# A graph layer on one core: nine gathered blocks to a list, an unrolled main stretch, and pack loads issued from ScalarE

## What was changed

The body gets nine blocks instead of eight (ten in three bodies), which makes 32 bodies, 30 lists and 291 blocks of what was 35 bodies, 33 lists and 280 blocks. The hardware loop over pairs of bodies is gone: all are written out, with constants for what were loop registers. The consuming steps are spread as (3, 1, 2, 1, 2, 1, 2, 2, 2) over the first nine blocks, where it was (3, 2, 2, 2, 1, 2, 2, 2) over eight. All loads of A packs for the lists are issued by ScalarE instead of SyncE: three at the end of the body before, the others at the start of a step. Source positions are loaded for block s + 8 in slot s, behind the slot's other loads, where it was block s + 7 ahead of them.

```diff
-    BODIES = 4
-    while BODIES * TILES * BLOCK + (BODIES - 2) * LIST < E:
+    BODIES = E // (BODY * BLOCK + LIST)
+    while True:
+        LISTS = BODIES - 2
+        STD = -(-(E - LISTS * LIST) // BLOCK)
+        if STD <= BODIES * BODY + BODY // 2:
+            break
         BODIES += 1
-    STD = BODIES * TILES
-    LISTS = BODIES - 2
+    SIZES = [BODY] * BODIES
+    for n in range(abs(STD - BODIES * BODY)):
+        SIZES[(n * (BODIES - 1)) % BODIES] += 1 if STD > BODIES * BODY else -1
+    STARTS = [sum(SIZES[0:k]) for k in range(BODIES)]
...
-            return ((-2, -1, 0), (1, 2), (3, 4), (5, 6), (7,), (8, 9), (10, 11), (12, 13))[i]
+            spread_out = ((-2, -1, 0), (1,), (2, 3), (4,), (5, 6), (7,), (8, 9), (10, 11), (12, 13))
...
-            for k in range(3):
-                body(k, k % 2, counts=True, consumes=k > 0, finishes=k > 1)
-            with eng.Fori(3, LISTS - 1, 2) as k:
-                body(k, 1, counts=True, consumes=True, finishes=True)
-                body(k + 1, 0, counts=True, consumes=True, finishes=True)
-            body(LISTS, 1, counts=False, consumes=True, finishes=True)
-            body(LISTS + 1, 0, counts=False, consumes=False, finishes=True)
+            for k in range(BODIES):
+                body(k, k % 2, counts=k < LISTS, consumes=0 < k <= LISTS, finishes=k > 1)
...
 # SyncE: open_list
-                load_pack(k, d, r, 0)
                 sp.wait_ge(slots_stored, (k + d) * (2 * DMA))
                 for q in range(4):
                     load_row(k, d, r, q)
-                for q in range(1, 3):
-                    load_pack(k, d, r, q)
...
 # SyncE: body
-                    if not beyond(s + ROWS_RING - 1, STD) and not (isinstance(s, int) and s == 0):
-                        load_src(s + ROWS_RING - 1, (i + ROWS_RING - 1) % ROWS_RING)
                     if not beyond(s + 3, STD):
...
+                    if not beyond(s + ROWS_RING, STD):
+                        load_src(s + ROWS_RING, s % ROWS_RING)
...
-                        if 3 <= j + 3 < PACKS:
-                            load_pack(k, 0, 1 - r, j + 3)
...
 # ScalarE: load_pack is the same function with act for sp
             def step_list(k, d, r, j):
+                if 3 <= j + 3 < PACKS:
+                    load_pack(k, d, r, j + 3)
...
 # ScalarE: body
+                    if k == 1 and i == 0:
+                        all_stored(act, A3_stored)
+                        for q in range(3):
+                            load_pack(1, 0, 0, q)
+                    hidden(s, s % ROWS_RING)
+                    if 0 < k < LISTS and i == SIZES[k] - 1:
+                        for q in range(3):
+                            load_pack(k, 1, r, q)
```

More of the change, by code:

```diff
@@ L22 @@
 DMA = 16
+BODY = 9
 LIST_TILES = 30
@@ L93, in gnn_kernel @@
     GROUPS = -(-BLOCKS // P)
-    BODIES = 4
-    while BODIES * TILES * BLOCK + (BODIES - 2) * LIST < E:
-        BODIES += 1
-    STD = BODIES * TILES
-    LISTS = BODIES - 2
+    BODIES = E // (BODY * BLOCK + LIST)
[4 more added lines that the diff above has]
+            break
+        BODIES += 1
+    SIZES = [BODY] * BODIES
+    for n in range(abs(STD - BODIES * BODY)):
+        SIZES[(n * (BODIES - 1)) % BODIES] += 1 if STD > BODIES * BODY else -1
+    STARTS = [sum(SIZES[0:k]) for k in range(BODIES)]
+    assert sum(SIZES) == STD and min(SIZES) >= 8
     LIST_BLOCK = STD
@@ L108, in gnn_kernel @@
     PADS = EDGE_TILES * P - E
-    assert CHUNKS % GROUP_CHUNKS == 0 and SLICES * SLICE == LIST_TILES and SLICES == TILES - 2 and ALL_BLOCKS <= GROUPS * P and STD <= BLOCKS
-    assert LAST_PACK == 2 and KINDS * WORDS + SLICE * KINDS <= 512 and LISTS % 2 == 1
+    assert CHUNKS % GROUP_CHUNKS == 0 and SLICES * SLICE == LIST_TILES and SLICES < BODY - 1 and ALL_BLOCKS <= GROUPS * P and STD <= BLOCKS
+    assert LAST_PACK == 2 and KINDS * WORDS + SLICE * KINDS <= 512
     PREP_LISTS = LISTS + 1
@@ L521, in steps_in @@
         def steps_in(k, i):
-            if isinstance(k, int) and not 0 < k <= LISTS:
+            spread_out = ((-2, -1, 0), (1,), (2, 3), (4,), (5, 6), (7,), (8, 9), (10, 11), (12, 13))
+            if not 0 < k <= LISTS or i >= len(spread_out):
                 return []
-            return ((-2, -1, 0), (1, 2), (3, 4), (5, 6), (7,), (8, 9), (10, 11), (12, 13))[i]
+            return spread_out[i]
         def main_stretch(eng, body):
-            for k in range(3):
-                body(k, k % 2, counts=True, consumes=k > 0, finishes=k > 1)
-            with eng.Fori(3, LISTS - 1, 2) as k:
-                body(k, 1, counts=True, consumes=True, finishes=True)
-                body(k + 1, 0, counts=True, consumes=True, finishes=True)
-            body(LISTS, 1, counts=False, consumes=True, finishes=True)
-            body(LISTS + 1, 0, counts=False, consumes=False, finishes=True)
+            for k in range(BODIES):
+                body(k, k % 2, counts=k < LISTS, consumes=0 < k <= LISTS, finishes=k > 1)
         def all_engines(eng, stretch, settle, nodes, general):
@@ L652, in load_row @@
                              ).then_inc(row_loaded[slot], DMA)
[L654 to L667, removed]
             def store_slots(k):
@@ L700, in body @@
             def body(k, r, counts, consumes, finishes):
-                for i in range(TILES):
-                    s = k * TILES + i
+                for i in range(SIZES[k]):
+                    s = STARTS[k] + i
                     hold(sp, z_ready, s)
@@ L710, in body @@
                         load_list(0)
-                    if not beyond(s + ROWS_RING - 1, STD) and not (isinstance(s, int) and s == 0):
-                        load_src(s + ROWS_RING - 1, (i + ROWS_RING - 1) % ROWS_RING)
                     if not beyond(s + 3, STD):
-                        load_meta(s + 3, (i + 3) % RING)
-                        load_at(s + 3, (i + 3) % RING)
-                        load_window(s + 3, (i + 3) % RING)
+                        load_meta(s + 3, (s + 3) % RING)
+                        load_at(s + 3, (s + 3) % RING)
+                        load_window(s + 3, (s + 3) % RING)
+                    if not beyond(s + ROWS_RING, STD):
+                        load_src(s + ROWS_RING, s % ROWS_RING)
                     if isinstance(k, int) and k == 0:
-                        for q in range(i * QUADS // TILES, (i + 1) * QUADS // TILES):
+                        for q in range(i * QUADS // SIZES[0], (i + 1) * QUADS // SIZES[0]):
                             if q == 0:
@@ L734, in body @@
                         store_slots(k)
-                    if i == 7 and counts and not (isinstance(k, int) and k == 0):
+                    if i == SIZES[k] - 1 and counts and not (isinstance(k, int) and k == 0):
                         open_list(k, 1, r)
@@ L1032, in hidden_slots, with load_pack @@
                 nc.scalar.activation(here, here, ACT.Relu).then_inc(slot_hidden, 1)
+            def load_pack(k, d, r, q):
+                hold(act, a_gathered, of_list(k, d, PACKS, user_before(r, q, 3) + 1))
+                slot = at_ring(r, q, 3)
+                if q < PACKS - 1:
+                    act.dma_start(a_pack[:, slot, :, :, :].rearrange("p c k d -> p c (k d)"),
+                                 A3_rows[:, 8 * q:8 * q + 8, :]).then_inc(pack_loaded[slot], DMA)
+                else:
+                    near = act.value_load(list_row[0:1, 1, bass.ds(k + (d - 1), 1)], min_val=0, max_val=NP - 2 * P)
+                    act.dma_start(a_pack[:, slot, 0:2, :, :].rearrange("p c k d -> p c (k d)"),
+                                 A3_rows[:, 8 * q:8 * q + 2, :]).then_inc(pack_loaded[slot], DMA)
+                    act.dma_start(a_pack[:, slot, 2:4, :, :].rearrange("p c k d -> p c (k d)"),
+                                 A3_tab[bass.ds(near, 2 * P), :].rearrange("(c p) k -> p c k", p=P)
+                                 ).then_inc(pack_loaded[slot], DMA)
             def step_list(k, d, r, j):
+                if 3 <= j + 3 < PACKS:
+                    load_pack(k, d, r, j + 3)
                 if 0 <= j - 1 < PACKS:
@@ L1048, in body @@
                     if not (isinstance(s, int) and s == 0):
-                        copy_sums(s - 1, (i - 1) % RING)
+                        copy_sums(s - 1, (s - 1) % RING)
                     todo = steps_in(k, i)
-                    hidden(s, i)
+                    if k == 1 and i == 0:
[6 more added lines that the diff above has]
+                            load_pack(k, 1, r, q)
                     for j in todo[:1]:
@@ L1060, in body @@
                     if not beyond(s + 2, STD):
-                        spread_one_hots(s + 2, (i + 2) % RING)
+                        spread_one_hots(s + 2, (s + 2) % RING)
                     if isinstance(k, int) and k == 0:
-                        for q in range(i * QUADS // TILES, (i + 1) * QUADS // TILES):
+                        for q in range(i * QUADS // SIZES[0], (i + 1) * QUADS // SIZES[0]):
```

(17 more changed lines are left out.)

## The computation

```python
def layer(x, edge_index, edge_attr, W1, b1, W2, b2):
    row, col = edge_index[0], edge_index[1]          # row = src, col = dst (sorted)
    combined = jnp.concatenate([x[row] * edge_attr[:, None], x[col]], axis=1)
    h = jax.nn.relu(combined @ W1 + b1)
    messages = h @ W2 + b2
    return jnp.zeros_like(x).at[col].add(messages)

x = _layernorm(x + layer(x, jnp.stack([src, dst]), edge_weight, W1, b1, W2, b2), axis=-1)
```

## Baseline

| | before |
|---|---|
| median of 3 runs | 3262.04 us (3251.54 to 3273.74) |
| the profiled execution | 3261.8 us |
| its span | 3259.9 us |
| TensorE busy | 2704.0 us (83%) |
| VectorE busy | 2576.9 us (79%) |
| GpSimd busy | 2164.2 us (66%) |
| ScalarE busy | 1972.1 us (60%) |
| DMA moved | 726.08 MB, mean 223 GB/s |
| chain that ended last | VectorE 33%, TensorE 19%, issue 16%, SyncE's queue 16%, DMA 9% |

### Profiler output for the unedited kernel

The page is one execution under the profiler, slowest core; times in us unless marked ns, Lnnn a source line. Parts: engine busy times, 40 slices in busy tenths (PEclk is TensorE's granted clock), DMA queues, the critical chain, the costliest instruction groups (busy, mean ns, idle before and its releaser), DMA issues.

```text
span 3259.9 us, 104532 instructions
## 1 busy us (share of the span) xinstructions
PE 2704.0 (83%) x33561; PEld 2515.6 (77%) x33561; DVE 2576.9 (79%) x7445; ACT 1972.1 (60%) x4209; POOL 2164.2 (66%) x2288
## 2 busy tenths in 40 slices
PE   6544899888888888888888888988888898888883
PEld 5433888888788888888888888888878888888882
DVE  3755888888788888888888888888888788888766
ACT  4433666666566666656656666666656566666667
POOL 3734667776676767667776777776767677777760
PEclk8755999999899999989999999999999989999995
DMA  8756788888788878788888888888888888888855
GB/s 250 239 152 189 218 223 226 235 236 237 219 235 221 238 215 237 217 229 223 234 221 232 231 226 232 225 233 233 239 232 234 223 226 227 231 220 230 231 152 157
DMA packets 932899, 726.08 MB, mean 223 GB/s; under 512 B 196490, under 2 KB 893064, under 8 KB 932161
## 3 DMA queue, kind: packets, MB, share of 16 engines
q1 hardware_dynamic: 859226, 566.72, 62.5%
q0 software_dynamic: 71680, 146.94, 16.8%
q10 hardware_dynamic: 1383, 4.95, 0.4%
HBM read 677.72 MB, written 40.56 MB: 220 GB/s over the span
## 4 chain that ended last, share of the span: by engine, by line
DVE 33%; PE 19%; issue 16%; SPq 16%; DMA 9%; DVEq 3%; ACT 3%; POOL 0%; ACTq 0%; POOLq 0%
DVE arrays L1395 8%; DVE arrays L1192 7%; PE bank L1733 5%; DVE arrays L1385 4%; PE bank L1671 4%; DVE arrays L1377 4%; DMA b_part<-B_tab 3%; DMA arrays<-slot_tab 3%; SPq L613 3%; PE bank L1746 3%; PE bank L1757 2%; SPq L659 2%; SPq L624 2%; DVE arrays L1181 2%; SPq L634 2%
## 5 line engine op out<-in xcount | busy, mean ns | idle before, releaser
L863 POOL DMA_INDIRECT rows<-A_tab,src_now x2240 | 2145.9, 958 | 954.6 <-issue 651.3
L1671 PE MATMUL bank<-arrays 128*128 128x64 f32 x4480 | 617.6, 297 | 122.5 <-DVE sumT L1202 111.0
L1671 PEld LDWEIGHTS bank<-arrays 128*128 128x128 f32 x4480 | 590.5, 213 | 135.9 <-issue 118.9
L1733 PE MATMUL bank<-spare,arrays 128*128 128x128 bf16 x9900 | 659.2, 226 | 33.5 <-DVE arrays L1395 32.9
L1733 PEld LDWEIGHTS bank<-spare,arrays 128*128 128x128 bf16 x9900 | 617.5, 102 | 46.4 <-issue 43.2
L1395 DVE SCALAR_TENSOR_TENSOR arrays<-bank,spare,arrays 128x128 f32<-128x128 f32 x1650 | 462.5, 341 | 198.4 <-PE bank L1733 195.3
L995 ACT ACTIVATE arrays<-arrays 128x1024 f32<-128x1024 f32 x280 | 296.0, 1057 | 524.0 <-DVE arrays L1192 495.2
L1192 DVE SCALAR_TENSOR_TENSOR arrays<-rows,meta_now,bank 128x128 f32<-128x128 f32 x2240 | 600.2, 338 | 0.9 <-PE bank L1661 0.9
L1757 PE MATMUL bank<-arrays 128*128 128x128 f32 x3300 | 461.7, 284 | 0.0
L1661 PE MATMUL bank<-b_part,spread 64*128 64x128 bf16 x6720 | 254.5, 226 | 195.3 <-DVE arrays L1192 152.3
L1757 PEld LDWEIGHTS bank<-arrays 128*128 128x128 f32 x3300 | 405.1, 194 | 3.8 <-issue 0.8
(11 more groups left out here) (157 smaller groups left out, 2878.9 us busy)
## 6 DMA issues: line engine op xcount, KB each, us to landing
spare<-A_tab SPq DMA_DIRECT2D x396, 768.0 KB
arrays<-slot_tab SPq DMA_DIRECT2D x396, 256.0 KB
rows<-A_tab,src_now POOLq DMA_INDIRECT x2240
at_row<-at_tab SPq DMA_DIRECT2D x560, 64.0 KB
b_part<-B_tab SPq DMA_DIRECT2D x560, 48.0 KB
spare<-A_tab SPq DMA_DIRECT2D x66, 192.0 KB
B_tab<-arrays SPq DMA_DIRECT2D x24, 384.0 KB, 2.8
A_tab<-spare SPq DMA_DIRECT2D x24, 384.0 KB, 2.7
```

The source lines that it names most:

```text
L863: nc.gpsimd.indirect_dma_start(out=rows[:, slot, t, :], out_offset=None, in_=A_tab, in_offset=bass.IndirectOffsetOnAxis(ap=src_now[:, slot ...
L1671: last = nc.tensor.matmul(win_ps[:, 0:WINDOW], hid[:, slot % 2, t, :], onehot[:, slot, t, :], start=(t == 0), stop=(t == TILES - 1))
L1733: last = nc.tensor.matmul(a_ps[:, j, :], a_spread[:, at_ring(r, q, 2), c, j * P:(j + 1) * P], a_pack[:, slot, 2 * j + c, part, :], start=( ...
```

## On the chip

New time over old: 0.9675, so faster.

The changed kernel takes 3159.77 us (median of 4 runs, 3157.83 to 3162.14), against 3267.89 us for the kernel before on the same chip (3251.54 to 3277.05). The ratio is 0.9675, with a 95% interval of 0.9632 to 0.9718, so it is 108 us faster. The profiled execution took 3162.14 us, with a span of 3160.4 us.

The account below looks back on a forecast made before the run. GpSimd's gathers were to become the bound: thirty bodies of 92.5 us against 33 of 86.2 save 70 us, and the bodies without a list add 13, so 3262 - 70 + 13 = 3205 us, range 3170 to 3255.

Parts of the forecast that it names:

- the bound moves to GpSimd: Bodies with a list: 9.1 blocks of 8 gathers at 1.25 us need 91 us on GpSimd, which becomes the bound.
- the list side of a body of nine: Work of a 9.1-block body besides gathers: 86 + 5 = 91 us, less SyncE's pack issue, some 88 to 90 us.
- the waits that would remain: GpSimd in bodies with a list: some waits remain beside 91 us of gathers, making 92.5 us a body.
- the floor: Whole kernel with no wait on GpSimd and about 90 us behind its last gather: near 3180 us.
- the two bodies without a list: Bodies without a list hold 20 blocks instead of 16; most of it hidden except 10 to 15 us.
- ScalarE held up: ScalarE's pack issues delay its rectifications and copies each step, 5 us more a body, about 3290 us; slower by over 1%: 0.07.

## Looking back

### Why the prediction was right in direction and in what binds, and wrong in size

**The main cause.** The kernel is faster because nine blocks to a list, instead of eight, let GpSimd gather almost without a wait. Its waits fell from 303.3 to 74.9 us, and its 88 more gathers cost only 78.0 + 49.6 us more, which is the whole gain in the gather stretch (100.8 us, of a span 99.5 us shorter). With eight blocks to a list put back in the changed kernel the time was 3236.94 us, and GpSimd waited 254.8 us. With the ratio kept and both helpers undone (packs on SyncE, source positions at the old place) it was 3167.36 us, against 3159.77 for the whole change. The bodies were written out in all of these; the written-out bodies and both helpers together were worth 27 us at eight blocks, and how much of this the first gives alone is open.

**Right: the bound moves to GpSimd.** The prediction read a gather as 944 ns and a gap of 307 ns, 1.25 us in all, and 64 of them as 80 us of the 86 us of a body. The changed kernel shows 1598 gathers in 2000 us, 1.25 us each, and ten blocks to a list (56 gathers more) took 72 us more than nine, with less work on every other engine.

**Near in the total, with its terms off: the list side of a body of nine.** The list side is all the work of a body but the gathers. The forecast was 88 to 90 us: 86, with 5 added for the blocks and 1 to 3 taken off for the packs' issue. In the changed kernel this side ran at 86.7 us a body while gathered rows lay ready for it (600 to 1800 us), and with one gather in eight left out it ran at 87. At eight blocks the helpers and the missing loop together took a body from 85.9 to 84.6 us, and by the medians 0.8 us off it (27 us in 33 bodies). From that kernel on, the ninth block added some 2 us and the tenth some 6 us, where 4.3 was the price of each. These are small differences of large numbers and rough. With neither helper the side ran at 85 us a body at nine blocks (600 to 1000 us), so what the helpers do for it there is open.

**Wrong: the waits that would remain.** The step that failed is "some waits will remain: 92.5 us a body", 1.5 us above the gathers' 91, 45 us in thirty bodies. There are almost none: from 600 to 2600 us, 22 bodies, GpSimd waited 4.6 us in all (0.6 us for positions, 4.0 us for VectorE), where the kernel before had 146.2 us. The waits of the kernel before came from a list side that was slower on average than the gathers (86 against 80 us), which kept the ring of eight blocks near full: GpSimd was 47 gathers, six blocks, ahead of VectorE at 600 us and at 2600 us. In the changed kernel it was also 47 ahead at 600 us, but only 8 at 1800 us and 10 at 2600 us, little more than one block. The rest of the ring stood open, and a pause of the list side that is shorter than this room no longer reaches the gathers. That last is argued from the counts; no run changed the depth of the ring. The 45 us are as much as the miss, 3159.77 us where 3205 (3170 to 3255) had been forecast.

**Wrong: the floor.** The prediction set it near 3180 us and gave no terms for it, and the kernel went below. Its own figures give less: 2328 gathers at 1.25 us are 2910 us, and with 72 us ahead of the first and 90 us behind the last that is 3072 us with no wait at all. With the waits that the kernel before had ahead of 320 us, 74.5 us for positions and VectorE, it would be some 3150 us. These waits fell as well, to 48.1 us, and the changed kernel had made 144 gathers by then instead of 128. With the early positions, first bodies of eight, nine and ten blocks had 72.5, 61.2 and 48.1 us of them, so most of it comes with the longer first body, over which the preparation of the packs is spread. With ten blocks and the positions at the old place it was 63.7 us, and 59.9 us with the packs on SyncE as well. So the early positions may have a part in it; with them alone undone the time was 3166.89 us, 7 us above the whole change, which the intervals don't separate.

**Wrong in size: the two bodies without a list.** They were charged 10 to 15 us. In the kernel before the last eight blocks ran at 4.3 us each, 34 us. In the changed kernel the last ten came at the pace of the gathers, 10 us each, 100 us, which is 66 us more. This did not come on top of thirty bodies at the gathers' pace alone: counted where the blocks are used up, bodies with a list ran at 86.7 us for a long time, as they drew on the stock of gathered rows. Behind the last gather the two kernels take 93.7 and 92.5 us.

**Did not come: ScalarE held up.** The way to the slower side was that pack issues hold ScalarE's steps by 5 us a body. The chain of waits of the changed kernel does pass through such an issue (a piece of 3.73 us in ScalarE's queue where a list opens). But the packs back on SyncE gave 3161.82 us, the same within the intervals, so in this kernel it does not matter which of the two issues them.

**What a share of busy time would have said.** GpSimd bound this kernel at 71% busy, with TensorE at 83% and VectorE at 78%. The Trainium skill, Perfetto Trace Analysis, section "Identifying the Most-Contended Engine", calls the occupancy percentage of VectorE, ScalarE and GpSimd a fair measure of how close they are to their roofline. This trace disagrees: GpSimd, which waited 4.6 us from 600 to 2600 us, shows 302.9 us busy in 400, 76%, as the 0.3 us between two gathers is not counted.

### What to carry to other kernels

Where one engine's work is a string of equal instructions, add the gap behind each to its duration before reading its busy share; here 71% busy was full. When work can be moved between two sides that run at the same time, compute the pace of each (here 84.6 against 80 us at eight blocks, about 87 against 90 at nine, 93 against 100 at ten) and take the setting nearest to where they cross. Once the steady side is the slower one and a deep ring lies between, look at how full the ring will be before charging waits on top; here there were none worth counting. Helpers that serve the side that no longer binds may stay or go: undoing both cost some 8 us by the medians here, and the intervals overlap.

### What the runs showed of the hardware that was not expected

In the main stretch the rate of the indirect gathers was the same at every load of the DMA engines that these runs have. It was 319 to 321 gathers in 400 us at a DMA share of 0.81 to 0.84 (the changed kernel) and 320 or 321 at 0.76 to 0.77 (ten blocks to a list), with a median of 944 ns in both, and six blocks, at eight gathers each, in 60 us at a share of 0.26 in the changed kernel's last body. This agrees with what the Trainium skill, Perfetto Trace Analysis, section "DMA Instruction — SWDGE (GPSIMD)", says of such instructions: their profiled time is the making of the descriptors, not the movement of the data. It was not so at the start: ahead of 320 us the changed kernel's 144 gathers took 152.27 us, 1.06 us each, and the longest 1.78 us, at a share of 0.70. Why is open.
